# Two attention passes over sorted edges: TensorE alternates target spreading and sums by batch, and VectorE merges before it compares targets

### What is the reference?

```python
alpha = a_src[src] + a_dst[dst] + a_edge          # layer 0; layer 2: (q[dst] * k[src]).sum(-1) / sqrt(C)
amax = segment_max(alpha, dst)
w = exp(alpha - amax[dst])
out = segment_sum(w[:, :, None] * value[src], dst) / (segment_sum(w, dst) + 1e-16)
```

### What does the change do?

On TensorE the turning of the next step's targets stays where it was. Their spreading no longer comes as a block ahead of the sums: batch 0 comes ahead, and then batch b+1 of the spreading goes ahead of batch b of the sums. On VectorE the comparisons for the next step (`match`) move behind the merge of this step and the store of its result, and in e0 behind `finish_blocks`, which runs after each second step. No operation is added or taken away.

```diff
-            def spread_targets(s, first=False):
+            def turn_targets(s, first=False):
                 ...
                 pe.wait_ge(S["local_taken"], s + 1)
-                for b, tiles in enumerate(BATCH):
-                    if b >= 2:
-                        pe.wait_ge(S["distance_taken"], s * NG + (b - 1))
-                    for j, t in enumerate(tiles):
-                        mmi = nc.tensor.matmul(psD[0:BN, b % 2, j * 128:(j + 1) * 128], pick[:, t, :], DT[:], start=True, stop=True)
-                    mmi.then_inc(S["picked"], 1)
-                pe.sem_inc(S["pe_waited"], 1)
+
+            def spread_targets(s, b):
+                if b >= 2:
+                    pe.wait_ge(S["distance_taken"], s * NG + (b - 1))
+                for j, t in enumerate(BATCH[b]):
+                    mmi = nc.tensor.matmul(psD[0:BN, b % 2, j * 128:(j + 1) * 128], pick[:, t, :], DT[:], start=True, stop=True)
+                mmi.then_inc(S["picked"], 1)
...
-                    spread_targets(s + 1)
+                    turn_targets(s + 1)
+                    spread_targets(s + 1, 0)
                     pe.wait_ge(S["sums_free"], s + 1)
                     for b, tiles in enumerate(BATCH):
+                        if b + 1 < NG:
+                            spread_targets(s + 1, b + 1)
                         pe.wait_ge(S["values_ready"], s * NG + b + 1)
...
                     prepare(s + 1, 1 - u)
-                    for b, tiles in enumerate(BATCH):
-                        dve.wait_ge(S["slots_free"], s * NG + (2 * NG + b + 1))
-                        match(tiles[0], tiles[-1] + 1)
                     dve.wait_ge(S["sums_done"], s + 1)
...
-                if gat:
-                    dve.drain()
-                    finish_blocks(i)
+                    if gat and u == 1:
+                        dve.drain()
+                        finish_blocks(i)
+                    for b, tiles in enumerate(BATCH):
+                        dve.wait_ge(S["slots_free"], s * NG + (2 * NG + b + 1))
+                        match(tiles[0], tiles[-1] + 1)
```

More of the change, by code:

```diff
@@ L570, in spread_targets @@
                 pe.wait_ge(S["local_taken"], s + 1)
-                for b, tiles in enumerate(BATCH):
-                    if b >= 2:
-                        pe.wait_ge(S["distance_taken"], s * NG + (b - 1))
-                    for j, t in enumerate(tiles):
-                        mmi = nc.tensor.matmul(psD[0:BN, b % 2, j * 128:(j + 1) * 128], pick[:, t, :], DT[:], start=True, stop=True)
-                    mmi.then_inc(S["picked"], 1)
-                pe.sem_inc(S["pe_waited"], 1)
+            def spread_targets(s, b):
[4 more added lines that the diff above has]
+                mmi.then_inc(S["picked"], 1)
             pe.sem_inc(S["slots_free"], 2 * NG)
-            spread_targets(0, True)
+            turn_targets(0, True)
+            for b in range(NG):
+                spread_targets(0, b)
+            pe.sem_inc(S["pe_waited"], 1)
             with pe.Fori(0, g["n_pairs"](pe)) as i:
```

### Where does the old version spend its time?

One profiled execution on the slowest core, in us unless ns is written; L12 is line 12 of the kernel. 1 busy time (PEld: TensorE's weight loads), 2 busy tenths in 40 slices (PEclk: granted clock), 3 DMA queues, 4 the chain that ended last, 5 costly groups with the idle time before them and its releaser, 6 DMA issues. The chain is left out here.

```text
span 4370.7 us, 62877 instructions
## 1 busy us (share of the span) xinstructions
PE 2827.8 (65%) x19910; PEld 2508.2 (57%) x19911; DVE 3051.4 (70%) x7133; ACT 1098.0 (25%) x1444; POOL 2744.4 (63%) x2665
## 2 busy tenths in 40 slices
PE   3677666767645556555557466666656657997688
PEld 2566566656635555555556355555545546887566
DVE  4767776777666666666665577777777776997545
ACT  2222232223212222222221122221222222443200
POOL 3777777777547777777771477777777742555000
PEclk7566666656567777777778677777777778999799
DMA  3222222222234555445552233333333323452453
GB/s 71 59 60 60 58 59 60 60 59 60 47 83 117 137 138 138 134 122 137 141 137 60 72 103 102 102 102 102 102 102 103 102 62 87 113 118 54 103 187 89
DMA packets 163299, 415.60 MB, mean 95 GB/s; under 512 B 61299, under 2 KB 88271, under 8 KB 156840
## 3 DMA queue, kind: packets, MB, share of 16 engines
q0 software_dynamic: 95296, 224.30, 19.5%
q1 hardware_dynamic: 64404, 187.52, 16.6%
q10 hardware_dynamic: 3432, 1.61, 0.1%
HBM read 345.77 MB, written 67.48 MB: 95 GB/s over the span
## 5 line engine op out<-in xcount | busy, mean ns | idle before, releaser
L557 POOL DMA_INDIRECT e21G<-table,e21src x858 | 850.3, 991 | 392.1 <-issue 256.2
L557 POOL DMA_INDIRECT e0G<-table,e0src x858 | 857.5, 999 | 311.0 <-issue 256.9
L1530 POOL DMA_INDIRECT t1G<-table,t1idx x806 | 790.3, 981 | 313.2 <-issue 241.4
L1603 PE MATMUL t1psW<-t1CO,t1G 128*128 128x192 f32 x1612 | 427.2, 427 | 308.4 <-issue 297.5
L1603 PEld LDWEIGHTS t1psW<-t1CO,t1G 128*128 128x128 f32 x1612 | 363.5, 255 | 315.6 <-issue 303.2
L590 PE MATMUL e0psQ<-Q,e0OT 121*128 x1716 | 305.8, 317 | 39.5 <-issue 35.0
L590 PEld LDWEIGHTS e0psQ<-Q,e0OT 121*128 121x128 f32 x1716 | 303.7, 281 | 45.0 <-issue 45.0
L597 PE MATMUL e21psQ<-Q,e21OT 121*128 x1716 | 243.5, 290 | 103.8 <-DVE e21G L841 64.2
L2270 POOL TENSOR_TENSOR e22Z<-e22Z,e22C 121x847 f32<-121x847 f32 (+1 forms) x104 | 200.2, 1955 | 166.5 <-ACT e22Z L2261 166.5
L597 PEld LDWEIGHTS e21psQ<-Q,e21OT 121*128 121x128 f32 x1716 | 209.2, 195 | 138.8 <-DVE e21G L841 93.6
L1842 DVE TENSOR_TENSOR t1AT<-t1AT,t1psW 128x192 f32 x186 | 65.0, 350 | 313.3 <-PE t1psW L1603 312.8
(11 more groups left out here) (448 smaller groups left out, 5795.1 us busy)
## 6 DMA issues: line engine op xcount, KB each, us to landing
e22C<-counts SPq DMA_DIRECT2D x26, 1487.0 KB
llC<-planes SPq DMA_DIRECT2D x52, 743.5 KB
Q<-in_type_p SPq DMA_DIRECT2D x62, 416.0 KB
counts<-X SPq DMA_DIRECT2D x13, 1487.0 KB
planes<-SKIP SPq DMA_DIRECT2D x26, 743.5 KB
counts<-RES SPq DMA_DIRECT2D x13, 1487.0 KB
e0G<-table,e0src POOLq DMA_INDIRECT x858
e21G<-table,e21src POOLq DMA_INDIRECT x858
```

Of the source, the lines that this page charges most:

```text
L557: nc.gpsimd.indirect_dma_start(out=G[:, u, t, 0:width], out_offset=None, in_=table, in_offset=bass.IndirectOffsetOnAxis(ap=src[:, u, t:t + ...
L1530: nc.gpsimd.indirect_dma_start(out=G[:, q % 2, t, :], out_offset=None, in_=table, in_offset=bass.IndirectOffsetOnAxis(ap=idx[:, q * GT + t ...
L1603: mmi = nc.tensor.matmul(psW[:, k % 2, 0:WIN * NBAS], G[:, q % 2, t, :], CO[:, k % 2, i].rearrange("p b w -> p (b w)"), start=(i == 0), st ...
```

### How fast was the old version?

| what | us |
|---|---|
| median of 3 runs (4368.39 to 4374.78) | 4371.73 |
| span of the profiled execution | 4370.7 |
| PE / DVE / ACT / POOL busy in it | 2827.8 / 3051.4 / 1098.0 / 2744.4 |
| e0: one round of two steps (L847 at 583.52, the next at 669.62) | 86.10 |
| e21: one step (L626 at 2972.96, the next at 3015.67) | 42.71 |
| POOL gathers of e21 (L557): 858, mean 991 ns, busy | 850.3 |
| idle of POOL just before them, all / without a releaser | 392.1 / 256.2 |

### Faster or slower?

Run time went up by 4.8%.

| kernel | median us | against before | 95% interval of the ratio |
|---|---|---|---|
| before | 4371.17 | | |
| changed | 4581.47 (4578.93 to 4585.99) | +210.3 us, 1.0482 | 1.0467 to 1.0497 |

The profiled execution of the changed kernel has a span of 4577.1 us. Nearly all of the loss is in the two passes, 201 of the 206 us between the two profiled executions: from the first weighted values of a pass to those of its last step, 25 steps later, e0 went from 1080.5 to 1179.2 us (+98.6) and e21 from 1066.6 to 1169.1 us (+102.5).

The account below looks back on a forecast made before the run. The prediction took both passes as bound by a VectorE and TensorE loop: e21 +4.2 us, 26 times, +110 us; e0 +6.6 us, 13 times, +86 us; together +196 us, trimmed a little to 4560 us, between 4485 and 4620.

Parts of the forecast that it names:

- The loop is bound by VectorE and TensorE, GpSimd's gathers are just behind: Both passes: scores, values, sums, merge, next scores set the pace; in e21 VectorE waits 0.76 us per step for gathers.
- 4.8 us of comparisons on the loop: VectorE's comparisons, nearly free while TensorE sums, would stand between merge and next scores, costing 4.8 us per e21 step.
- gather waits and gaps: Savings taken off each e21 step: 0.76 us of VectorE's waits for gathers and about 0.4 us of issue gaps hidden.
- 4.7 was forecast: In e0 after u = 1 the comparisons would follow the finish, adding 4.7 us per round.
- The late Relu ends 2.9 us behind the sums and delays the exponential by 0.6 us: In e21, ScalarE's 3.82 us Relu would end about 2.9 us after the sums; the merge's exponential waits 0.6 us more.
- psQ of e0 starts 1.9 us later after u = 0: These matmuls (11.88 us) would start about 3 us behind the sums instead of 1.16, adding 1.9 us per round.
- TensorE's sums end where they did: Sums (9.95 us) and 25 spread tiles (about 4 us) would end near 2990.3 to 2991, today 2990.8.

Follow-up runs that it names:

- e21: Not a run: one of the kernel's two passes, 25 steps from first to last weighted values; it went from 1066.6 to 1169.1 us in the changed kernel.
- e21O: Not a run: a 128x484 f32 buffer in a profile row, written by a VectorE TENSOR_TENSOR of 0.86 us.

### Why was the prediction right, and which of its terms were not?

The kernel went from 4371.2 to 4581.5 us, forecast was 4560. The main cause has two parts, and both were shown by runs. First, VectorE's comparisons, once hidden under TensorE's sums, now stand on the loop of the step, between the merge and the next scores: with VectorE's new order alone the kernel took 4475.3 us (+103). Second, TensorE's alternation of spreading and sums delays ScalarE's Relu over all one-hot targets until after the sums, where the merge's exponential and the next step's psQ matmuls wait for it: with the Relu cut in two, and nothing else of the change taken back, the kernel took 4463.7 instead of 4581.5 us (118 less).

**The loop is bound by VectorE and TensorE, GpSimd's gathers are just behind: right.** VectorE waited 0.76 us per step for gathers in e21; its way from first score to next values fell from 22.48 to 21.53 us when the rest of the step grew, and with the comparisons of the changed kernel made twice a step of e21 took 4.92 us longer from the exponential to the first score.

**4.8 us of comparisons on the loop: the mechanism right, the size too high.** The forecast took them nearly in full and subtracted 1.2 us a step, for gather waits and gaps. With VectorE's order alone a step of e21 grew by 2.44 us, not by 3.6: the stretch from exponential to first score grew by only 3.96, as VectorE's wait for psQ ahead of the first score (18.1 us in 25 steps before) was covered by the comparisons, the copy of the sums came 0.53 us earlier because no comparison held it back, and the way from first score to next values, in which the gather waits lie, gave back 0.93 us. In e0 a round of two steps grew by 3.6 us, where 4.7 was forecast.

That hold on the merge is seen in the kernel before: the comparisons there were paced by the sums, and the last two ended only behind the last sum (2980.85 + 9.95 = 2990.80). The copy of the sums came 0.56 us behind the sums per step of e21, and 1.07 us in e0; in the changed kernel it is 0.04 us in both. So the comparisons were not quite free under the sums, as the forecast had them.

```profile
2990.59 0.86 DVE L821 TENSOR_TENSOR e21O<-iota,e21dstf 128x484 f32<-128x484 f32 x2 [0.32 <-PE e21psA L614]
2991.36 0.30 DVE L900 COPY e21acc<-e21psA 121x145 f32<-121x145 f32 x1
```

**The late Relu ends 2.9 us behind the sums and delays the exponential by 0.6 us: right from the end of the sums in e21, half of the Relu's price.** The Relu ended 2.91 us behind the sums. The exponential moved from 2.16 to 2.82 us behind them, by 0.66 (the forecast's own 2.9 less 2.1 would be 0.8). But without the hold of the comparisons it would come earlier than before: with the Relu in two in the changed kernel it comes 1.57 us behind the sums. So the lateness of the Relu costs 1.24 us per step of e21 (copy of the sums to exponential, 2.78 against 1.54 us). In e0 that stretch is 2.81 us in every step, against 1.55 with the Relu in two, and the forecast reckoned nothing for it after u = 1.

**psQ of e0 starts 1.9 us later after u = 0: right, but its price was twice that.** It started 3.08 instead of 1.16 us behind the sums, and the step grew by 4.0 us. The forecast kept the length of these 66 matmuls, and that was the term missed: they ran longer, 13.7 against 11.5 us in the mean of 13 steps. In two steps laid side by side it was 14.2 against 11.9 us, at a granted clock of 0.50 against 0.61.

**TensorE's sums end where they did: 0.5 us a step short in e21, and wrong as a steady number.** From the first values to the end of the sums it was 15.50 us before and 16.01 after the change in e21 (15.50 and 15.39 in e0). The copy of the sums hides this, 16.06 and 16.04 us behind the first values, because it is no longer held back. In the changed kernel it came between 14.8 and 18.7 us behind them from step to step, before between 15.6 and 16.5. The windows view of two steps of the changed kernel shows equal work in 18.66 and 14.82 us, at a granted clock of 0.64 and 0.83 (the third number from the end of each row; the first two are the window and its length):

```profile
3127.88:3146.54 18.66, 17.91 (x91) 15.39 (x91) 6.88 (x18) 6.38 (x10) 11.56 (x11) 0.64 0.27 77
3177.28:3192.10 14.82, 14.07 (x91) 12.12 (x91) 6.88 (x18) 6.38 (x10) 8.72 (x8) 0.83 0.22 63
```

So the total was near (+189 forecast, +210 measured) in part by luck, as errors cancelled. In e21 a step grew by 4.10 us against 4.2: the sums ended 0.50 us later (forecast: nothing), the exponential came 0.66 us later behind them (0.6), the way on to the first score grew by 3.89 (4.4, the comparisons less the gaps) and the rest shrank by 0.95 (0.76). In e0 a round grew by 7.9 us against 6.6: 4.0 after u = 0 (1.9) and 3.9 after u = 1 (4.7). Split by cause the forecast was further off: it gave the comparisons some 155 us and the Relu's lateness some 40. Measured, the comparisons moved alone cost 103 us, and cutting the Relu in two in the changed kernel gave back 118, some 22 us of it in e21 because TensorE's sums also ended sooner. These two are measured from different kernels and don't add up to 210.

**The two parts are worth more together than apart.** TensorE's part alone took 4435.5 us (+64), VectorE's alone 4475.3 us (+103), the sum is 167 and not 210. Alone, the late Relu is partly hidden: in e0 after u = 1 the comparisons still hold back the merge as long as the Relu does (step 48.54 against 48.55 us), and in e21 the way from first score to next values, with its gather waits, shrinks by 0.78 us. With the comparisons out of the way and the gather waits used up, that cover is gone: the alternation on top of VectorE's new order costs 106 us (4475.3 to 4581.5). The price of 118 us is therefore that of the Relu within the whole change. With TensorE's part alone, cutting the Relu in two gave back 32 us (4435.5 to 4403.9).

ScalarE stands in all of this with 24% of its time busy. Its exponential waits only for what is ahead of it in its own queue. The Trainium skill says on its page "PSUM — Partial Sum Buffer", section "Engine vs sequencer instructions", that ScalarE's queue is strictly first in, first out. The trace agrees: in one step of e21 in the changed kernel the exponential's input was ready at 3148.10, and it started at 3149.36, within 0.1 us of the end of the Relu (3149.45).

What stays open: the alternation has a part of its own that the Relu doesn't explain, +30 us in TensorE's part alone with the Relu in two (4403.9 us), and none that shows when VectorE's new order is there too (4463.7 us, against 4475.3 without the alternation). In e0 of the former, a step u = 0 is 2.2 us longer than before the change in the mean: the sums end 1.0 us later and psQ takes 1.1 us longer. The alternating groups of sums that open a step run at little more than half speed, 2.25 against 1.23 us for eight matmuls, and how many do so varies from step to step. Going back and forth between the two kinds of matmuls shows little price of its own: eight sums take 1.23 us between spreads at the higher level, and 1.20 us in the unbroken block of the kernel before (66 in 9.90 us). What decides how many groups run slow, and with it the sign, was not tested.

### What carries over to other kernels?

Before work is moved behind another piece, look for what it was hidden under: in e21 the same comparisons held the merge back by 0.5 us a step under the sums, and moved behind the merge they made the step 2.4 us longer. When a producer is stretched out to alternate with other work, look at the consumer that waits for all of it: here a single Relu of 3.82 us over the whole tile moved from the shadow of the sums to behind them, on an engine that was 24% busy, and with it cut in two the kernel took 118 us less, where the whole loss was 210. Costs that hide in the same idle time must be summed per step and not per change, as idle time covers only once: 64 and 103 us apart were 210 together.

### What did the runs show of the hardware?

The same work of a step of e21, from the first values to the copy of the sums, took between 14.8 and 18.7 us in one execution; in two steps laid side by side it was 14.82 us at a granted clock of 0.83 and 18.66 us at 0.64. The 66 psQ matmuls ran at a granted clock of 0.50 after TensorE had idled for 3.1 us in e0, in a pass in which TensorE also waits long for VectorE. On the two levels, the Trainium skill ("TensorE: Matmul & The Clock Gate", section "What's actually happening") gives 1.2 GHz for the array after idling and 2.4 GHz under load. The trace comes near that ratio: eight sum matmuls took 2.25 us at the start of a step, after a wait, and 1.23 us further on, a factor of 1.8.
